# g split on ScalarE and VectorE and turned by DMA transposes, ten low halves on GpSimd, the base product in two calls

## The edit

The g of a half tile is split before it is turned: ScalarE writes its high half `gh` (`g_head`), VectorE the rest `gl` (`g_rest`), both f16 in SBUF, and SyncE's queue turns each by a transposing DMA into `gT_hi` and `gT_lo` (`turn_g`), two per half tile, 64 in all. TensorE's transposes of g are gone, with their claims on the two shared PSUM banks. The factor YS that scaled g at the transposes is put into D, into a column of decays and into y's own scale; the square's junk output goes to `gh`.

GpSimd gets the low halves of group 0 that are listed in POOLP (two wide pieces and four that are two halves each: ten halves), by a scaling and a subtraction each, and the four low halves of the prefix's h. It also scales D. The base product of the end is made in two calls. The router's weights are made in fewer dependent steps. The calls of all engines, the loads and the claims on PSUM banks stand in new orders; load_conv comes earlier.

```diff
+POOLP = [("g", 0, 1, 0), ("g", 0, 1, 1)] + [("o", 0, q) for q in range(4)]
 # SyncE
+            def turn_g(T, h):
+                sp.wait_ge(glo_done, 2 * T + h + 1)
+                wait_pos(sp, op_done, T)
+                for src, dst in ((gh, gT_hi), (gl, gT_lo)):
+                    sp.dma_start(dst[:, 4 * h:4 * h + 4, :], src[:, h, :], transpose=True).then_inc(gT_ld[h], 16)
...
             load("o", 7, 3)
             load("m", 4, 0)
             load("f", 0)
+            turn_g(14, 0)
+            turn_g(14, 1)
             load("f", 1)
             load("f", 2)
             load("f", 3)
             load("f", 4)
+            turn_g(15, 0)
+            turn_g(15, 1)
 # TensorE
-            def g_transposes(T, h):
-                p = ("TG", T, h)
-                pe.wait_ge(gm_done, 2 * T + h + 1)
-                claim_x(p)
-                src = g_half(T, h)
-                for c in range(XB // 2):
-                    r = tr(x_bank(p)[:, c * P:(c + 1) * P], src[:, c // 2, c % 2 * P:(c % 2 + 1) * P], ident[:])
-                r.then_inc(tg_done, 1)
-
             def out_product(T):
-                pe.wait_ge(gl_done, 2 * T + 2)
+                for h in range(2):
+                    pe.wait_ge(gT_ld[h], 32 * (T + 1))
                 wait_pos(pe, acc_done, T)
...
             def ffn_base(i):
                 p = ("FB", i)
                 claim_proj(p)
-                for q in range(2):
-                    piece_loaded(pe, ("f", q))
-                pe.wait_ge(fh_done, KT * (i + 1))
-                for k in range(KT):
-                    mm(proj_bank(p)[:, :], f_hT[i][:, k, :], f_wb[k], start=(k == 0), stop=False)
+                piece_loaded(pe, ("f", 0))
+                for k in range(KT // 2):
+                    pe.wait_ge(fh_done, KT * i + k + 1)
+                    mm(proj_bank(p)[:, :], f_hT[i][:, k, :], f_wb[k], start=(k == 0), stop=False)
+
+            def ffn_base_rest(i):
+                piece_loaded(pe, ("f", 1))
+                pe.wait_ge(fh_done, KT * (i + 1))
+                for k in range(KT // 2, KT):
+                    mm(proj_bank(("FB", i))[:, :], f_hT[i][:, k, :], f_wb[k], start=False, stop=False)
 # ScalarE
-                A(junk[:], g_half(T, h), ACT.Square, scale=SQS, accum_out=sumsq[:, T % 2, h:h + 1]).then_inc(sq_done, 1)
-
-            def gT_head(T, h):
-                act.wait_ge(tg_done, 2 * T + h + 1)
-                wait_pos(act, op_done, T)
-                A(gT_hi[:, 4 * h:4 * h + 4, :].rearrange("p c n -> p (c n)"), x_bank(("TG", T, h))[:, :], ACT.Copy, scale=YS).then_inc(gh_done, 1)
+                wait_pos(act, gT_ld[h], 32 * T)
+                A(by(gh[:, h, :].bitcast(BF16), CQ), g_half(T, h), ACT.Square, scale=SQS, accum_out=sumsq[:, T % 2, h:h + 1]).then_inc(sq_done, 1)
+
+            def g_head(T, h):
+                act.wait_ge(sq_done, 2 * T + h + 1)
+                A(by(gh[:, h, :], CQ), g_half(T, h), ACT.Copy).then_inc(gh_done, 1)
 # VectorE
-            def gT_rest(T, h):
-                dve.wait_ge(gh_done, 2 * T + h + 1)
-                V.scalar_tensor_tensor(gT_lo[:, 4 * h:4 * h + 4, :].rearrange("p c n -> p (c n)"), x_bank(("TG", T, h))[:, :], YS,
-                                       gT_hi[:, 4 * h:4 * h + 4, :].rearrange("p c n -> p (c n)"), op0=ALU.mult, op1=ALU.subtract).then_inc(gl_done, 1)
+            def g_rest(T, h):
+                dve.wait_ge(gh_done, 2 * T + h + 1)
+                V.tensor_tensor(by(gl[:, h, :], CQ), g_half(T, h), by(gh[:, h, :], CQ), ALU.subtract).then_inc(glo_done, 1)
 # the router's weights, VectorE
-                step(3, V.tensor_tensor(r[:, 3, 0:1], r[:, 2, 0:1], r[:, 2, 1:2], ALU.add))
-                step(4, V.reciprocal(r[:, 3, 1:2], r[:, 3, 0:1]))
-                step(5, V.tensor_scalar(r[:, 4, 0:2], r[:, 2, 0:2], r[:, 3, 1:2], 2.0, ALU.mult, ALU.mult))
...
+                V.tensor_scalar(r[:, 3, 0:1], r[:, 2, 1:2], 1.0, 0.5, ALU.add, ALU.mult).then_inc(frt_step[i], 1)
+                dve.wait_ge(frt_step[i], 4)
+                V.scalar_tensor_tensor(r[:, 7, :], r[:, 6, :], r[:, 2, 1:2], r[:, 5, :], op0=ALU.mult, op1=ALU.add).then_inc(frt_step[i], 1)
+                dve.wait_ge(frt_step[i], 5)
+                V.reciprocal(r[:, 3, 1:2], r[:, 3, 0:1]).then_inc(frt_step[i], 1)
+                dve.wait_ge(frt_step[i], 7)
+                V.scalar_tensor_tensor(by(f_hw[i], R), by(lr_bank[i][:, 0:H], R), r[:, 3, 1:2], spread(r[:, 7, :], NE, R), op0=ALU.mult, op1=ALU.mult).then_inc(fhw_done, 1)
 # GpSimd
+            def scale_skip():
+                pool.wait_ge(d_ld, 16)
+                G.tensor_scalar(dsk[:], dsk[:], YS, None, ALU.mult).then_inc(dsk_done, 1)
+            def prefix_h_rest(k):
+                pool.wait_ge(hhp_done, k + 1)
+                G.tensor_tensor(hT_lo[:, k, 0:PRE], h32[:, k, 0:PRE], hT_hi[:, k, 0:PRE], ALU.subtract).then_inc(hlp_done, 1)
+            def split_lo_0(*p):
+                pool.wait_ge(hi_done[p[0]], piece_no(p) + 1)
+                parts = piece_parts(p)
+                for _, _, r, scale in parts:
+                    G.tensor_scalar(r, r, scale, None, ALU.mult).then_inc(lop_step[p[0]], 1)
+                n = len(parts) * [x for x in POOLP if x[0] == p[0]].index(p)
+                for q, (hi, lo, r, _) in enumerate(parts):
+                    pool.wait_ge(lop_step[p[0]], n + q + 1)
+                    ins = G.tensor_tensor(lo, r, hi, ALU.subtract)
+                    if q == len(parts) - 1:
+                        ins.then_inc(lop_done[p[0]], 1)
```

More of the change, by code:

```diff
@@ L144, in build @@
         ident = sb("ident", [P, P])
-        ones = sb("ones", [P, P])
+        ones = sb("ones", [P, 1])
         sumsq = sb("sumsq", [P, 2, 2])
@@ L216, in build @@
         lo_done = {k: sem(f"lo_done_{k}") for k in "xgo"}
+        lop_done = {k: sem(f"lop_done_{k}") for k in "go"}
+        lop_step = {k: sem(f"lop_step_{k}") for k in "go"}
         a_done, t0_done, t1_done, t2_done, t3_done, si_done = (
@@ L350, in _ @@
             load("m", 0, 1)
+            load("m", 1, 0)
             load("m", 1, 1)
@@ L364, in _ @@
             load("x", 0, 3)
+            load("o", 0, 0)
+            store_sums()
             load("o", 0, 1)
-            store_sums()
+            load_decay(0, 0)
             load("x", 0, 4)
-            load_decay(0, 0)
             load_decay(0, 1)
@@ L372, in _ @@
             load("x", 1, 0)
+            load("x", 1, 1)
+            load("x", 1, 2)
+            load_decay(1, 1)
             load("o", 0, 3)
[L374 to L383, removed]
+            load("g", 1, 0, 0)
@@ L384, in _ @@
+            load("x", 1, 3)
+            load("x", 1, 4)
+            load_decay(2, 0)
+            load_decay(2, 1)
+            load("g", 1, 0, 1)
+            turn_g(0, 0)
+            load_decay(3, 0)
+            turn_g(0, 1)
+            for g in range(4):
                 load("g", g + 1, 1, 0)
+                load("g", g + 1, 1, 1)
                 load("x", g + 2, 0)
+                load("x", g + 2, 1)
+                turn_g(2 * g + 1, 0)
+                turn_g(2 * g + 1, 1)
+                load_decay(2 * g + 3, 1)
@@ L386, in _ @@
                 load("o", g + 1, 0)
-                load("g", g + 1, 1, 1)
+                load("x", g + 2, 2)
                 load("o", g + 1, 1)
+                load("g", g + 2, 0, 0)
+                load("x", g + 2, 3)
+                load("x", g + 2, 4)
+                load_decay(2 * g + 4, 0)
                 load("o", g + 1, 2)
-                load_decay(2 * g + 3, 0)
-                load_decay(2 * g + 3, 1)
+                load_decay(2 * g + 4, 1)
                 load("o", g + 1, 3)
+                load("g", g + 2, 0, 1)
@@ L393, in _ @@
+                turn_g(2 * g + 2, 0)
+                turn_g(2 * g + 2, 1)
+                load_decay(2 * g + 5, 0)
+            load("g", 5, 1, 0)
+            load("g", 5, 1, 1)
+            load("x", 6, 0)
             load("x", 6, 1)
+            turn_g(9, 0)
+            turn_g(9, 1)
+            load_decay(11, 1)
+            load("o", 5, 0)
             load("x", 6, 2)
+            load("o", 5, 1)
             load("m", 3, 0)
+            load("m", 3, 1)
+            load("g", 6, 0, 0)
@@ L396, in _ @@
+            load("x", 6, 3)
+            load("x", 6, 4)
             load_decay(12, 0)
-            load("m", 3, 1)
-            load("x", 6, 3)
-            load("g", 6, 0, 0)
+            load("o", 5, 2)
             load_decay(12, 1)
-            load("x", 6, 4)
+            load("o", 5, 3)
             load("g", 6, 0, 1)
+            load("x", 7, 0)
+            turn_g(10, 0)
+            turn_g(10, 1)
+            load_decay(13, 0)
             load("g", 6, 1, 0)
-            load("x", 7, 0)
@@ L405, in _ @@
-            load("o", 6, 0)
             load("x", 7, 1)
             load("g", 6, 1, 1)
+            turn_g(11, 0)
+            turn_g(11, 1)
+            load_decay(13, 1)
+            load("o", 6, 0)
             load("o", 6, 1)
```

(311 more changed lines are left out.)

1230 lines of the change are left out of this document (462 added, 768 removed), and 3 rows, old and new, of the table PIECES.

## What the kernel has to compute

```python
mod = (silu(c) @ wmod)                       # six rows: sa, ca, ga, sb, cb, gb
h = layernorm(x) * (1 + ca) + sa
proj = h @ in_proj_w.T                       # gate | x, B, C | dt
xBC = silu(conv4(proj_xBC) + conv_b)         # causal, depthwise
scores = einsum(C, B) * Ldec * dt            # chunks of 32, 128 heads of 64, 8 groups
y = scores @ x + (C * exp(cum)) @ prev_state + D * x
g = y * silu(gate)
g = g * rsqrt(mean(g * g, per group) + eps) * norm_w
x = x + ga * (g @ out_w.T)
h = layernorm(x) * (1 + cb) + sb
x = x + gb * (h @ W_base.T + b_base + top-2 routed LoRA(h))
```

## Where the time went without the edit

| | us |
|---|---|
| median of 3 runs | 595.31 (595.08 to 595.37) |
| profiled execution, its own time | 595.69 |
| its span, slowest core (core 7) | 593.9 |
| TensorE (PE) busy | 546.3 (92%) |
| VectorE (DVE) busy | 547.2 (92%) |
| ScalarE (ACT) busy | 454.7 (77%) |
| GpSimd (POOL) busy | 281.2 (47%) |
| weight loads on TensorE (PEld) busy | 290.9 (49%) |

### Profiler output for the unedited kernel

The page is one execution under the profiler, slowest core; times in us unless marked ns, Lnnn a source line. Parts: engine busy times, 40 slices in busy tenths (PEclk is TensorE's granted clock), DMA queues, the critical chain, the costliest instruction groups (busy, mean ns, idle before and its releaser), DMA issues.

```text
span 593.9 us, 9727 instructions; the slowest of 8 cores (586.4 to 593.9 us)
## 1 busy us (share of the span) xinstructions
PE 546.3 (92%) x3217; PEld 290.9 (49%) x3217; DVE 547.2 (92%) x796; ACT 454.7 (77%) x838; POOL 281.2 (47%) x225
## 2 busy tenths in 40 slices
PE   0669899999999999999999999999999999999586
PEld 0424444554555555545555555555555554554343
DVE  4779999899999999999899989999999999999855
ACT  1576996886999599968986899869986979469221
POOL 1000256735484348424762457353833575356730
PEclk9998899999999999999999999999999999999699
DMA  7665341544345434345243516344274715062300
GB/s 226 178 205 161 119 155 40 193 158 143 107 170 176 146 113 143 120 162 180 71 173 144 159 59 214 142 178 141 72 231 156 268 55 168 16 243 72 107 1 35
DMA packets 24369, 83.18 MB, mean 140 GB/s; under 512 B 3072, under 2 KB 3584, under 8 KB 24320
## 3 DMA queue, kind: packets, MB, share of 16 engines
q1 hardware_dynamic: 24032, 82.56, 41.5%
q10 hardware_dynamic: 288, 0.00, 0.0%
HBM read 81.90 MB, written 0.66 MB: 139 GB/s over the span
## 4 chain that ended last, share of the span: by engine, by line
PE 75%; DVE 13%; issue 4%; DMA 4%; ACT 3%; SPq 0%; DVEq 0%; ACTq 0%
PE bank L453 19%; PE bank L454 18%; PE bank L455 18%; PE bank L539 4%; DVE z L1446 4%; PE bank L560 4%; PE bank L574 4%; DMA raw<-in_w 4%; PE bank L593 2%; PE bank L567 2%; DVE wo_lo L1438 1%; DVE wx_lo L1438 1%; PE bank L678 1%; PE bank L614 1%; ACT dec L1015 1%
## 5 line engine op out<-in xcount | busy, mean ns | idle before, releaser
L1446 DVE SCALAR_TENSOR_TENSOR z<-bank,conv_c,z 128x511 f32<-128x511 f32 (+3 forms) x240 | 166.1, 713 | 2.5 <-ACT z L959 0.8
L453 PE MATMUL bank<-hT_hi,wx_hi 128*128 128x512 f16 (+1 forms) x320 | 119.5, 373 | 6.2 <-DVE hT_lo L1596 5.5
L454 PE MATMUL bank<-hT_lo,wx_hi 128*128 128x512 f16 (+1 forms) x320 | 119.6, 374 | 0.0
L455 PE MATMUL bank<-hT_hi,wx_lo 128*128 128x512 f16 (+1 forms) x320 | 119.3, 373 | 0.0
L2229 POOL TENSOR_TENSOR s_lo<-dec,s_hi 128x1024 f16<-128x1024 f32 x32 | 69.5, 2173 | 41.7 <-ACT s_hi L1023 41.6
L2236 POOL TENSOR_TENSOR g_sb<-g_sb,yin 128x512 f32<-128x512 f32 x32 | 42.9, 1341 | 78.3 <-DVE g_sb L1502 68.6
L1015 ACT ACTIVATE dec<-dec,cols 128x128 f32<-128x128 f32 x256 | 76.6, 387 | 0.2
L2211 POOL TENSOR_TENSOR x_lo<-xdt,x_hi 128x512 f16<-128x512 f32 x32 | 39.6, 1238 | 74.5 <-ACT x_hi L997 74.5
L959 ACT ACTIVATE z<-bank,conv_c 128x512 f32<-128x512 f32 x80 | 60.2, 753 | 13.9 <-PE bank L455 13.6
L950 ACT ACTIVATE wo_hi<-raw,nw 128x512 f16<-128x512 f32 x64 | 42.4, 711 | 27.6 <-issue 26.6
L1438 DVE SCALAR_TENSOR_TENSOR wx_lo<-raw,wx_hi 128x1024 f16<-128x1024 f32 x40 | 55.9, 1398 | 5.1 <-ACT wx_hi L950 5.1
(11 more groups left out here) (183 smaller groups left out, 1231.6 us busy)
## 6 DMA issues: line engine op xcount, KB each, us to landing
raw<-in_w SPq DMA_DIRECT2D x119, 512.0 KB, 5.2
dec<-cum_dram SPq DMA_DIRECT2D x32, 512.0 KB, 4.6
xpre<-in_x SPq DMA_DIRECT2D x4, 256.0 KB, 9.2
raw<-in_x SPq DMA_DIRECT2D x2, 256.0 KB, 2.7
out<-xc SPq DMA_DIRECT2D x2, 256.0 KB, 2.0
S<-in_wdt SPq DMA_DIRECT2D x1, 256.0 KB, 11.5
raw<-in_w SPq DMA_DIRECT2D x1, 256.0 KB, 4.1
raw<-in_bb SPq DMA_DIRECT2D x1, 256.0 KB, 4.3
```

The source lines that it names most:

```text
L453: mm(out_ap, ah, bh, start=(k == 0), stop=False)
L454: mm(out_ap, ah, bl, start=False, stop=False)
L455: last = mm(out_ap, al, bh, start=False, stop=(k == n_k - 1))
L1446: V.scalar_tensor_tensor(zv, proj_bank(("A", g, j))[:, 0:w - s], conv_w(g, j, 3 - s), zv, op0=ALU.mult, op1=ALU.add).then_inc((t1_done, t2 ...
```

## Timing with the edit

Slower: a run takes 0.99% more time than it did.

The changed kernel takes 600.79 us (median of 20 runs; the one before 595.18 us in 20 runs beside them). The ratio is 1.0099, with a 95% interval of 1.0084 to 1.0114: 1% slower. The profiled execution took 600.68 us, and its slowest core, core 1, spans 598.9 us.

What follows compares the result with a forecast made beforehand. The prediction took TensorE to bound the kernel's middle, with VectorE 3% behind. It summed 595.3 - 7 (middle) - 3 (start) + 3 (end transposes) - 1 (router) to about 587 us, range 573 to 602.

Steps and rivals of the forecast that it cites:

- TensorE bounds the middle, and 7 us of its 19.6 us can be collected: Middle: TensorE gives up 19.6 us of transposes; VectorE's room allows 12 us, counted as 7 us gained after unavoidable waits.
- The low half of g keeps its 0.68 us on VectorE: Per half tile: VectorE's subtraction, now read from SBUF, stays at 0.68 us, so no gain was counted.
- The ten low halves on GpSimd give 3 us at the start: Group 0: about 10 us leave busy VectorE for GpSimd, slower but with time to spare; 3 us gained.
- The transposes at the end cost 3 us: Between the last two output products: four transposes wait for the first product; 3 us lost, perhaps at the lower clock.
- the shorter router chain: At the end: the shorter chain for the router gives back 1 us.
- The strongest way to a slower kernel: In-order queue: 64 transposing DMAs, each as long as four times its bytes, starve ScalarE and TensorE; near 608 us.

## Looking back

### Why the prediction was wrong

The prediction was 587 us, a gain of 8 us; the kernel took 600.8 us, a loss of 5.6. The main cause is the last 70 us of the kernel. From VectorE's `y_inter` of tile 14 (the scaling of the part of y that comes from the carried state) to the last output product's end they cost 7.9 us more on the median core (3.8 + 2.3 + 1.8), which is more than the 6.8 us that the middle, from the first `y_inter` to that one, gained. Two smaller losses come on top: 1.9 us at the start, and 1.9 us because the slowest core now ends further behind the median core (4.8 instead of 2.9 us). With the last tile's g turned by TensorE, x loaded earlier, the last state computed first and ten low halves given back to VectorE, and the transposing DMAs kept for all other tiles, the kernel took 589.4 and 591.6 us, faster than the one before (594.8 to 597.3 us beside it).

The profiled slowest cores are 13 us away from the forecast (+5.0 instead of -8). Of these 3.8 us lie ahead of the product of tile 14 (new orders), 3.3 at the start (low halves on GpSimd), 2.9 in the last product and the wait for it, 2.7 in the middle and 0.4 in the last stretch.

Step by step:

- **TensorE bounds the middle, and 7 us of its 19.6 us can be collected: right in direction, its size in part luck.** The middle shrank from 445.4 to 438.6 us on the median core. A group took 63.1 us before and 61.1 after at best, 2.0 of the 2.45 us per group that TensorE gave up. But the last two of its seven groups gained nothing: on core 3 they took 66.0 and 63.1 us before and 66.3 and 63.6 after. The forecast had cut 12 us to 7 by a guess, so that it met 6.8 so closely is luck. The metric is the slowest core, and there only 4.3 us came: the middle, equal within 0.8 us on all cores before, now differs by 7 us between cores. The forecast took one core's gain for all. What makes the cores uneven was not settled, but the transposing DMAs are the first suspect. With plain copies in their place the middle differed by 3 us between cores (one execution), and the slowest core ended 2.3 and 1.9 us behind the median core (two executions). In 54 executions with transposes, of the changed kernel and its variants, it was 4.6 us on average and as low as 2.3 us only twice.

- **The low half of g keeps its 0.68 us on VectorE: wrong, without much effect.** It took 1.02 us on average, 0.675 at least and 2.6 at most. Before, one operand was in PSUM, and the time was always 0.67 to 0.69 us. The Trainium skill, in "SBUF — State Buffer", section "SBUF: two separate sides", has VectorE with two SBUF inputs and a reading GpSimd operation take one pair of ports in turn, the later one blocked for the whole instruction; these times agree. The longest one, 2.62 us from 476.26 us on, met a GpSimd subtraction that had begun at 475.75 and took 2.58. The other low halves became cheaper (1024 wide for x: 1.40 to 1.24 us), so that VectorE's busy time still fell from 547.2 to 535.7 us.

- **The ten low halves on GpSimd give 3 us at the start: wrong in sign.** The forecast counted VectorE's relief, about 10 us, and called GpSimd's time spare. GpSimd needed 33.0 us for them, and its queue is in order: masks, the first low half of the scores and the scaling of the first state stood behind, and TensorE idled 5.7 us for that state (2.7 to 5.7 us over the cores). The first `y_inter` came at 87.1 us instead of 85.2. With only these halves back on VectorE it came at 84.7 us, and the kernel's ratio to the one before fell from 1.0099 to 1.0056. Over all profiled executions the size is less sure than the sign: 86.1 to 87.6 us in six with the halves on GpSimd, and 84.2, 84.5, 84.7 and 86.5 us in four without. That GpSimd was busy for 47% of the span before says nothing of the 30 us in which it is needed.

- **The transposes at the end cost 3 us: mis-sized.** The forecast saw that they start only when the product of tile 14 is done, and priced them as the landing of one plain load, 4.6 us, less the 1.6 us waited before. They came with 2.3 us more up to the product of tile 15 and 1.8 us more in it, since TensorE ran it at a granted clock of 0.50 for 4 us after the idle stretch; on the slowest core 3.8 + 2.0. The chain is three issues of 1.2 us each, then 2.55 us from the fourth issue to its landing, 6.3 us in all, and not one landing. Turned by TensorE again, with x early, both stretches together fell from 18.2 to 12.3 us. The share of the transposes alone is open, as the late x holds the same product as long (below). The last stretch, with the shorter router chain, gave back 0.6 us where 1 us was counted.

- **What the forecast left out altogether: the new orders at the end.** 3.8 us were lost before the product of tile 14, with no transpose involved: with plain copies they were lost as well. VectorE took the last state behind a low half that it had to wait for, and TensorE idled 4.9 us for it; VectorE also made the late modulation row (`weighted(4, ...)`) just ahead of that product, 2.1 us of waiting. Putting the state first gave back 2.3 of the 3.8 us. The same late row holds the ring buffer that the load of x waits for, and x stands ahead of `mixed(0)`, which frees the one output bank. So with the transposes replaced by faster plain copies TensorE still waited, 6.8 us, for that bank, and with the last g turned by TensorE but x still late the two last products began 11.8 us apart, as good as the 11.9 of the changed kernel.

- **The strongest way to a slower kernel, transposes starving the weight loads, did not happen.** Its 608 us were given without a sum. With plain copies of the same bytes the median middle was 438.1 us, against 438.6. The kernel got slower by its ends and, by 1.9 us, by cores that drifted apart, in which the transposes may have a part.

A transposing DMA of 128 KB took 2.5 us from issue to landing, a plain one 2.0 us, and 1.18 and 1.24 us against 0.47 and 0.60 to issue. The Trainium skill, in "Advanced Engine Details and Errata", section "X-Bar Transpose (TRN2)", calls transposing DMAs on this chip as fast as regular ones. For the landing that is nearly what the runs show; for the issue it is not, and in a serial chain of four it is the issue that counts.

### What to carry to other kernels

Price a replaced step where nothing hides it: a DMA that costs the median core nothing in a pipelined middle costs its whole chain, issue by issue, at the last tile (6.3 us here), and a clock drop behind it. Keep the old way for that tile. When work moves to an idle engine, look at what waits in that engine's queue at that hour, and when one wait is taken away, read which wait stands right behind it before counting the gain. With eight cores, a gain is worth what the slowest gets.

### What the runs showed of the hardware

- A transposing DMA of a 128x512 f16 tile, SBUF to SBUF, took 1.18 to 1.24 us to issue (plain 0.47 to 0.60) and 2.5 us from issue to landing (plain 2.0); these are medians.
- GpSimd's scaling of a 128x512 f32 piece by a column took 1.68 us on average (1.56 at least, 2.53 at most), slower than its two-operand subtraction of the same width (1.16 us); a 128x1024 piece took 3.12 us. VectorE did scaling and subtraction of 128x512 together in 0.85 us.
- A low half of an output weight on VectorE, 0.85 us on average, took 2.61 us where it met GpSimd's low half of the scores. The timeline of VectorE, its chain of waits for the second of the two, then the timeline of GpSimd, core 1 after:

```profile
544.42 4.37 DVE L1410 SCALAR_TENSOR_TENSOR wo_lo<-raw,nw,wo_hi 128x512 f16<-128x512 f32 x2 [1.42 <-ACT wo_hi L981]
```
```profile
546.18 2.61 DVE wo_lo L1410
```
```profile
545.67 2.57 POOL L2189 TENSOR_TENSOR s_lo<-dec,s_hi 128x1024 f16<-128x1024 f32 x1
```
